# Unread 512-column matmuls ahead of the mLSTM loop and of the expert stage of a two-layer transformer kernel

## The chip, the cores and the metric

The kernel runs on one core of one Trainium2 chip. The metric is the device time of one execution in microseconds (us), smaller is better. The engines are PE (TensorE: matmuls, with its weight loads shown apart as PEld), DVE (VectorE), ACT (ScalarE), POOL (GpSimd) and SP (SyncE, here a queue of transfers).

## What is computed

The input is x of 16 sequences, 128 tokens each, 128 features. Four sublayers follow one another, each with a layer norm ahead and a residual behind:

```
x = x + attention(layernorm(x), ctx, boxes)      16 heads of 64, box bias in the logits
x = x + quantised_ffn(layernorm(x))              128 -> 512 -> 128, 8-bit steps
x = x + mlstm(layernorm(x), ctx)                 8 heads of 16
x = x + moe(layernorm(x))                        16 experts of 64, top 2, and a shared expert
```

The change lies in the last two. An mLSTM head computes, with gates `ig`, `fg` (products of q, k, v with small kernels):

```
log_D = (cumulative sums of log_sigmoid(fg), differences, lower triangle) + ig.T
D = exp(log_D - rowmax);   C = (q @ k.T / 4) * D
h = C / (max(|C.sum|, exp(-rowmax)) + eps) @ v, then an RMS norm
```

The mixture of experts takes a softmax over 16 router logits, keeps the two largest, and adds each expert's `silu(x @ g) * (x @ u) @ d` times its coefficient, and the shared expert's.

## The kernel before

The program is a row of blocks (`with nc.Block()`), each with one instruction list per engine. At a block's end every engine meets the others at a barrier: each list opens with a branch that waits for the barrier's release. Inside a block the engines meet at semaphores only. The blocks that matter:

- **the mLSTM preparation** (first block of `mlstm_phase`): PE multiplies the gates' kernels with the context (L1870), transposes the normalised x in 4 groups (L1885), finishes the gate products, transposes the gates (L1894), and after a chain of DVE, ACT and POOL steps transposes `guard` (L1897). DVE, POOL, ACT and SP then write the row sums as narrow rows `rowW` and `rowX` by transfers (L1814, L1768).
- **the mLSTM loop** (second block): for each of 16 sequences b and two groups of 4 heads, PE writes the exponents (`exponents(b)`: a mask, L1957, two matmuls of 512 columns, and eight narrow matmuls on `rowW`, `rowX`, L1965) and the scores (L1977); ACT exponentiates (L2010); DVE multiplies into `cmat` (L2041); ACT rounds it to half precision (L2015); POOL computes the low half (L1940); PE multiplies both halves with v (`values(b - 2)`, L1987). POOL also makes constants for the last stage in between (L1916 to L1931). After the loop DVE and POOL finish the sublayer (L2079 to L2100, L1946) while PE has nothing to do.
- **the expert stage** (`moe_phase`, one block, the last): DVE and ACT finish the statistics and normalise x (L1382 to L1411), PE transposes it in 4 groups of 4 (`turned(t)`, L2357) with ACT and DVE taking the halves out (L2226, L2285), PE makes the router's logits (L2362), then the products of the shared and the first routed experts (L2370) while DVE computes the router's coefficients (L2294 to L2321). From `coef_ready` on PE turns the coefficients (L2419), spreads them (L2407) and runs the experts' products and down products (L2370, L2377) to the end.

`steps["given"]` counts the square roots that ACT has delivered; the fourth is the one at the end of the mLSTM loop (L2030). The lines about the three places:

```python
            mm.then_inc(gatesT_psum, 1)
            pe.wait_ge(guard_ready, 1)
...
            pe.wait_ge(qS_in, 16 * 4 * GH)
            pe.wait_ge(qS_lo_in, 16 * 2 * GH)
            pe.wait_ge(ahead["kS_in"], 16 * 6 * GH)
            for b in range(B):
                exponents(b)
...
            mm_ = nc.tensor.matmul
            for t in range(NT):
                wait_normalised(pe, steps, 3, t)
```

Of the kernel before, what the change touches and what calls it, by code (L numbers as in the profile page):

```python
# [16 lines left out]
P = 128  # L17
# [38 lines left out]
def after(eng, sem, value):  # L56

    if isinstance(value, int) and value <= 0:
        return
    eng.wait_ge(sem, value)  # L60
# [1318 lines left out]
def aggregate(v, order, mv, bnst, rows):  # L1379

    for b in rows:
        order.add(v.bn_aggr(mv[:, b], bnst[:, b]))  # L1382
# [32 lines left out]
def wait_normalised(pe, steps, phase, t):  # L1415

    groups = B // 4 * (phase - 1) + t + 1
    pe.wait_ge(steps["dve_xn"], (4 - ACT_XN) * groups)
    pe.wait_ge(steps["act_xn"], ACT_XN * groups)
# [270 lines left out]
def mlstm_phase(nc, T, sb, scope, x_sb, ctx_sb, ctxT2, ident, identb, bnst, mv, rstd, steps, later, ahead):  # L1690
# [7 lines left out]
    RING = 3  # L1698
# [39 lines left out]
    def place(b):  # L1738

        return HALF * (b % 2) + b // 2  # L1740
# [5 lines left out]
    with ExitStack() as prep, nc.Block() as block:  # L1746
        psT = [prep.enter_context(nc.psum_tensor(f"psMT{i}", [P, 4, P], F32)) for i in range(2)]
# [11 lines left out]
        @block.sync  # L1759
        def _(sp):  # L1760
            sp.wait_ge(qhi_ready, 4)
            stack_part(sp, qS, qT2, 0, 0, qS_in)
            stack_part(sp, qS, qT2, 2, 0, qS_in, range(0, GH - 2))

            sp.wait_ge(parts_ready, NSPLIT)
            sp.wait_ge(ahead["rows_set"], 2)
            for part in range(NSPLIT):
                sp.dma_start(rows_of(rowX, part), peak3[:, part]).then_inc(peak_in, 16)  # L1768
# [94 lines left out]
        @block.tensor  # L1863
        def _(pe):
            mm_ = nc.tensor.matmul

            def gate_products(b, s, src):

                for x_part, w_part in PARTS:
                    mm = mm_(psI[:, place(b)], src[:, x_part, b],  # L1870
                             gk2[:, w_part, s].rearrange("p (k j r) -> p k r j", k=2, r=2),
                             start=(b == 0 and s == 1 and x_part + w_part == 0),
                             stop=(b == B - 1 and s == 0 and x_part == 1), skip_group_check=True)
                return mm

            pe.wait_ge(gk_ready, 1)
            for b in range(B):
                for s in (1, 2):
                    gate_products(b, s, ctxT2)
            for t in range(4):  # L1880
                wait_normalised(pe, steps, 2, t)
                if t >= 2:
                    pe.wait_ge(qlo_ready, t - 1)
                for j in range(4):
                    mm = nc.tensor.transpose(psT[t % 2][:, j], xn[:, 4 * t + j], ident[:])  # L1885
                mm.then_inc(qT_psum, 1)

            pe.wait_ge(qlo_ready, 4)
            for b in range(B):
                mm = gate_products(b, 0, qT2)  # L1890
            mm.then_inc(gate_psum, 1)
            pe.wait_ge(gates_ready, 4)
            for k in range(2):
                mm = nc.tensor.transpose(psF[:, k], gates[:, k].rearrange("p s r j c -> p (s r j c)"), ident[:])  # L1894
            mm.then_inc(gatesT_psum, 1)
            pe.wait_ge(guard_ready, 1)
            nc.tensor.transpose(psE[:], guard[:], ident[:]).then_inc(guard_psum, 1)  # L1897

    with ExitStack() as loop, nc.Block() as block:
        psA = [loop.enter_context(nc.psum_tensor(f"psMA{i}", [P, GH, P], F32)) for i in range(RING)]  # L1900
        psS = [loop.enter_context(nc.psum_tensor(f"psMS{i}", [P, GH, P], F32)) for i in range(RING)]
# [46 lines left out]
        @block.tensor  # L1948
        def _(pe):
            mm_ = nc.tensor.matmul  # L1950

            def exponents(b):

                for g in range(G):
                    n = G * b + g
                    after(pe, d_ready, n - RING + 1)
                    mm_(psA[n % RING][:], identb[:], future[:].unsqueeze(1).to_broadcast([P, GH, P]), start=True,  # L1957
                        stop=False, skip_group_check=True)
                if b == 0:
                    pe.wait_ge(peak_in, 16 * NSPLIT)  # L1960
                    pe.wait_ge(gain_in, 16 * NSPLIT)
                for j in range(GH):
                    for g in range(G):
                        at = 32 * (2 * (b % 2) + g)
                        mm = mm_(psA[(G * b + g) % RING][:, j], rowW[at:at + 2 * NSPLIT, j, b // 2],  # L1965
                                 rowX[at:at + 2 * NSPLIT, j, b // 2], start=False, stop=(j == GH - 1),
                                 skip_group_check=True)
                        if j == GH - 1:
                            mm.then_inc(a_psum, 1)

            def scores(b):

                after(pe, c_ready, G * b + 1 - RING + 1)
                for j in range(GH):
                    for g in range(G):
                        at = 64 * g
                        mm = mm_(psS[(G * b + g) % RING][:, j], kS[at:at + STACK, j, b], qS[at:at + STACK, j, b],  # L1977
                                 start=True, stop=True)
                        if j == GH - 1:
                            mm.then_inc(s_psum, 1)  # L1980

            def values(b):
                pe.wait_ge(clo_ready, G * b + G)
                after(pe, sq_ready, b - 1)
                for h in range(H1):
                    for c_part, v_part in PARTS:
                        mm = mm_(psN[b % 2][:, h], cmat2[:, b % 3, c_part, h % 2, h // 2], v2[:, v_part, b, h],  # L1987
                                 start=(h == 0 and c_part + v_part == 0), stop=(h == H1 - 1 and c_part == 1),
                                 skip_group_check=True)
                mm.then_inc(n_psum, 1)  # L1990

            pe.wait_ge(qS_in, 16 * 4 * GH)
            pe.wait_ge(qS_lo_in, 16 * 2 * GH)
            pe.wait_ge(ahead["kS_in"], 16 * 6 * GH)
            for b in range(B):
                exponents(b)
                scores(b)
                if b >= 2:
                    values(b - 2)
            values(B - 2)  # L2000
            values(B - 1)
# [31 lines left out]
        def _(dve):  # L2033
# [59 lines left out]
            def statistics(t):  # L2093
                dve.wait_ge(x_ready, t + 1)
                for b in range(4 * t, 4 * t + 4):
                    order.add(v.bn_stats(bnst[:, b], x_sb[:, b]))
# [8 lines left out]
            order.sync()  # L2105
            aggregate(v, order, mv, bnst, range(B - 4))
            statistics(3)


def moe_phase(nc, sb, scope, x_sb, ident, identb, bnst, mv, rstd, steps, later, out):  # L2110
# [9 lines left out]
    RING = 4  # L2120
# [31 lines left out]
    psY = [scope.enter_context(nc.psum_tensor(f"psEY{i}", [P, TG, P], F32)) for i in range(2)]  # L2152
# [11 lines left out]
    def turned(t):  # L2164

        return psG[t % 2][:].rearrange("p (b d) -> p b d", b=TG)
# [13 lines left out]
    with nc.Block() as block:  # L2180
        @block.sync
        def _(sp):
            for t in range(NT):
                sp.wait_ge(y_ready, t + 1)
                sp.dma_start(out[TG * t:TG * t + TG].rearrange("b s d -> s b d"),
                             x_sb[:, TG * t:TG * t + TG]).then_inc(stored, 16)
            sp.wait_ge(stored, 16 * NT)
# [161 lines left out]
        @block.tensor  # L2349
        def _(pe):  # L2350
            mm_ = nc.tensor.matmul
            for t in range(NT):
                wait_normalised(pe, steps, 3, t)
                if t >= 2:
                    pe.wait_ge(xlo_ready, t - 1)
                for j in range(TG):
                    mm = nc.tensor.transpose(turned(t)[:, j], xn[:, TG * t + j], ident[:])  # L2357
                mm.then_inc(xT_psum, 1)
            pe.wait_ge(xlo_ready, NT)
            for b in range(B):  # L2360
                for x_part, w_part in PARTS:
                    mm = mm_(psR[:, b], xT2[:, x_part, b], rw2[:, w_part], start=(b == 0 and x_part + w_part == 0),  # L2362
                             stop=(b == B - 1 and x_part == 1), skip_group_check=True)
# [112 lines left out]
```

## Time and profile before

| | us |
|---|---|
| median of 3 runs | 518.25 |
| the profiled execution, its own time | 518.86 |
| its span, first to last instruction | 517.1 |
| PE busy | 415.8 (80%) |
| DVE, ACT, POOL busy | 393.8, 360.7, 284.6 |
| mean granted TensorE clock | 0.844 |

The three runs took 518.12, 518.25 and 519.51 us. The profiled execution stands 0.61 us above their median, and 1.8 us of its time lie outside the span. A granted clock of 1.00 is 2.4 GHz and 0.50 is 1.2 GHz; these two levels are the only ones in this trace. In a timeline row the first number is the start in us from the span's start, the second the duration of the run of instructions; what stands in brackets is how long the engine had been idle and what released it.

### The profile page before, as it was taken

The page shows a single profiled execution, that of the slowest core. Times are in us where ns is not written, and L with a number is a line of the kernel's source. Part 1 is how long each engine was busy: PE and PEld are TensorE (multiplying, and loading weights), DVE is VectorE, ACT ScalarE, POOL GpSimd, SP SyncE. Part 2 cuts the span into 40 slices and gives each one's busy share as a digit, 9 for nine tenths or more (in the row PEclk, how much of TensorE's full clock was granted, in tenths as well). Part 3 has the DMA queues.
Part 4 walks back from the last instruction along what each step waited for, and adds up shares of the span by engine and source line. Part 5 has one row for each costly group of instructions (what it writes and reads, how often), then busy time and mean ns, then how long its engine had stood idle before and what let it go on. Part 6 is the DMA issues. An engine that isn't in the chain of part 4 may idle for free. (4 is left out here: it accounts for less than half of the span.)

```text
span 517.1 us, 14936 instructions
## 1 busy us (share of the span) xinstructions
PE 415.8 (80%) x5715; PEld 315.5 (61%) x5715; DVE 393.8 (76%) x942; ACT 360.7 (70%) x676; POOL 284.6 (55%) x327
## 2 busy tenths in 40 slices
PE   5337878999999999999997574553988318999996
PEld 5326767888888888988885411431544214566664
DVE  7986786898988888888987698853676787666665
ACT  3686695989898998989865387653877535654553
POOL 3442696767576777676543050135999530667562
PEclk9758998999999999999999855755555556999999
DMA  7400700000000000000000150033000000000000
GB/s 197 137 1 2 180 2 3 3 2 3 3 0 0 3 2 1 0 1 1 4 3 1 20 95 11 2 79 59 1 3 1 2 0 1 0 3 22 22 17 27
DMA packets 19251, 11.83 MB, mean 23 GB/s; under 512 B 10064, under 2 KB 17128, under 8 KB 19192
## 3 DMA queue, kind: packets, MB, share of 16 engines
q1 hardware_dynamic: 18220, 10.07, 8.5%
q0 software_dynamic: 384, 0.60, 0.6%
q8 instruction: 38, 0.62, 0.5%
q10 hardware_dynamic: 588, 0.36, 0.3%
q14 instruction: 21, 0.17, 0.1%
HBM read 6.64 MB, written 1.05 MB: 15 GB/s over the span
## 5 line engine op out<-in xcount | busy, mean ns | idle before, releaser
L852 POOL TENSOR_TENSOR gprob<-gprob 128x512 f16<-128x512 f32 x64 | 76.4, 1210 | 54.9 <-ACT gprob L1148 54.7
L1148 ACT CAST gprob<-gprob 128x512 f16<-128x512 f32 x64 | 38.0, 617 | 14.1 <-DVE gprob L1235 14.1
L2203 POOL TENSOR_TENSOR inter<-inter 128x512 f16<-128x512 f32 x30 | 34.7, 1158 | 23.7 <-ACT inter L2255 23.7
L1235 DVE SCALAR_TENSOR_TENSOR gprob<-psG,prob 128x512 f32<-128x512 f32 x64 | 41.1, 684 | 6.2 <-issue 3.8
L1227 DVE TENSOR_REDUCE negmax<-aux 128x4 bf16<-128x512 f32 x64 | 41.6, 683 | 2.1 <-PE aux L960 1.5
L2248 ACT ACTIVATE act_g<-psEG 128x512 f32<-128x512 f32 x32 | 19.1, 597 | 30.7 <-PE psEU L2370 30.2
L2333 DVE TENSOR_TENSOR prod<-act_g,psEU 128x512 f32<-128x512 f32 x32 | 22.0, 687 | 23.1 <-ACT act_g L2248 22.9
L1940 POOL TENSOR_TENSOR cmat<-cmat 128x512 f16<-128x512 f32 x32 | 37.8, 1212 | 2.2 <-ACT cmat L2015 1.9
L1129 ACT ACTIVATE qT<-aux,biasT 128x128 f32<-128x128 f32 x124 | 35.4, 372 | 4.4 <-PE aux L937 4.3
L1172 ACT ACTIVATE prob<-psS 128x512 f32<-128x512 f32 x64 | 34.9, 602 | 4.6 <-PE psS L978 4.5
L1005 PE MATMUL psV<-vx,gprob 128*128 128x65 f16 x768 | 34.3, 195 | 4.5 <-issue 2.0
L2041 DVE SCALAR_TENSOR_TENSOR cmat<-psMS,decay 128x512 f32<-128x512 f32 x32 | 20.8, 686 | 22.0 <-ACT decay L2010 21.2
L970 PE MATMUL psS<-qT,kT 64*128 64x128 f32 x512 | 36.3, 281 | 0.0
L1005 PEld LDWEIGHTS psV<-vx,gprob 128*128 128x128 f16 x768 | 29.6, 98 | 10.3 <-issue 5.5
L1018 PE MATMUL aux<-woT,attT 128*128 128x128 f32 x256 | 32.7, 280 | 1.0 <-ACT attT L1142 1.0
L970 PEld LDWEIGHTS psS<-qT,kT 64*128 64x128 f32 x512 | 31.1, 187 | 1.7
L1018 PEld LDWEIGHTS aux<-woT,attT 128*128 128x128 f32 x256 | 30.0, 192 | 1.3 <-ACT attT L1142 1.3
L2370 PE MATMUL psEG<-xTe,moe_w 128*128 128x512 f16 x108 | 30.3, 391 | 0.0
L1142 ACT COPY attT<-aux 128x512 f32<-128x512 f32 x32 | 18.7, 586 | 16.3 <-PE aux L1013 16.3
L2370 PE MATMUL psEU<-xTe,moe_w 128*128 128x512 f16 x108 | 29.9, 386 | 0.0
L1244 DVE TENSOR_TENSOR att<-psV,rsum 128x256 f32<-128x256 f32 x64 | 27.2, 425 | 3.3
L937 PE MATMUL aux<-xT,wT 128*128 (+1 forms) x372 | 26.4, 222 | 2.7 <-PEq L331 2.7
(367 smaller groups left out, 1189.7 us busy)
## 6 DMA issues: line engine op xcount, KB each, us to landing
kS<-ctxT SPq DMA_DIRECT2D x24, 64.0 KB, 2.3
out_dram<-x_sb SPq DMA_DIRECT2D x4, 256.0 KB, 2.4
qS<-qT SPq DMA_DIRECT2D x12, 64.0 KB, 2.8
raw<-in_L_xattn_Wq_dram SPq DMA_DIRECT2D x1, 512.0 KB, 10.4
raw<-in_L_xattn_Wk_dram SPq DMA_DIRECT2D x1, 512.0 KB, 6.9
raw<-in_L_xattn_Wv_dram SPq DMA_DIRECT2D x1, 512.0 KB, 7.0
raw<-in_L_xattn_Wo_dram SPq DMA_DIRECT2D x1, 512.0 KB, 6.5
w<-in_L_ffn_w_dram SPq DMA_DIRECT2D x2, 256.0 KB, 3.0
```

Of the source, the lines that this page charges most:

```text
L852: nc.gpsimd.tensor_tensor(side(gprob2[:, pair, 1], z), side(gprob[:, pair], z), side(gprob2[:, pair, 0], z), ALU.subtract).then_inc(gplo_r ...
L970: mm_(psS[odd][:, j], kT[rows_of(h), par, h // 2], qT[rows_of(h), par, h // 2], start=(j == 0), stop=False, skip_group_check=True)
L1005: mm = mm_(v[:, j * (DK + 1):(j + 1) * (DK + 1)], gprob2[:, u // 2, p_part, HG * (u % 2) + j], vx2[:, par, v_part, h], start=(j == 0 and p ...
L1018: mm = mm_(into, attT[:, c], woT[:, c], start=(c == 0), stop=(c == CH - 1))
L1129: ins = nc.scalar.activation(qT[:, par, c], frm[:, j], ACT.Identity, bias=biasT[:, c:c + 1])
L1148: nc.scalar.copy(side(gprob2[:, pair, 0], z), side(gprob[:, pair], z)).then_inc(gphi_ready, 1)
L1172: nc.scalar.activation(prob[:, u // 2, HG * (u % 2):HG * (u % 2) + HG], psS[u % 2][:], ACT.Exp, scale=DK ** -0.5 / W_UP ** 2).then_inc(pro ...
L1227: v.tensor_reduce(negmax[:, u], psM[u // 2][u % 2][:], AX.X, ALU.max, negate=True).then_inc(negmax_ready, 1)
L1235: v.scalar_tensor_tensor(out=side(gprob[:, pair], z), in0=psG[z][:], scalar=1e-6 * G_UP, in1=side(prob[:, pair], z), op0=ALU.max, op1=ALU. ...
L1940: nc.gpsimd.tensor_tensor(cmat2[:, b % 3, 1, g], cmat[:, b % 2, g], cmat2[:, b % 3, 0, g], ALU.subtract).then_inc(clo_ready, 1)
L2203: nc.gpsimd.tensor_tensor(inter2[:, ring, 1], inter[:, ring], inter2[:, ring, 0], ALU.subtract).then_inc(lo_ready, 1)
L2370: mm = mm_(banks[bank][:], w2[:, kind, w_part, e], xT2[:, x_part, TG * t:TG * t + TG], start=(w_part + x_part == 0), stop=(w_part == 1))
```

## The change

A helper `keep_clock` issues `count` matmuls of the identity with the identity, broadcast to 512 columns, into a PSUM bank that nobody reads before it is written anew. It is called on PE's list in three places: 10 between the transposes of the gates and the wait for `guard`, into `psT[0]`; 12 at the start of the loop's block, ahead of its waits, into `psS[2]`; and 34 at the start of the expert stage, into `psY[0]`, behind a wait for the fourth square root. Nothing else changes; lines behind the first place shift by one, those behind the helper by more.

```diff
@@ mlstm_phase, preparation, PE
             mm.then_inc(gatesT_psum, 1)
+            keep_clock(nc, psT[0], identb, identb, 10)
             pe.wait_ge(guard_ready, 1)
             nc.tensor.transpose(psE[:], guard[:], ident[:]).then_inc(guard_psum, 1)
@@ mlstm_phase, loop, PE
+            keep_clock(nc, psS[RING - 1], identb, identb, 12)
             pe.wait_ge(qS_in, 16 * 4 * GH)
             pe.wait_ge(qS_lo_in, 16 * 2 * GH)
@@
+def keep_clock(nc, bank, identb, data, count):
+    for n in range(count):
+        nc.tensor.matmul(bank[:], identb[:], data[:].unsqueeze(1).to_broadcast([P, 4, P]), start=True, stop=True)
@@ moe_phase, PE
             mm_ = nc.tensor.matmul
+            pe.wait_ge(steps["given"], 4)
+            keep_clock(nc, psY[0], identb, identb, 34)
             for t in range(NT):
                 wait_normalised(pe, steps, 3, t)
```

Two places of PE's list show where the new work stands. The first is the end of the preparation and the start of the loop; before:

```order
L1894 MATMUL psMF<-ident,gates 128x128 x2
L1897 MATMUL psME<-ident,guard 128x128
L1746 UNCONDITIONAL_BRANCH
L1948 UNCONDITIONAL_BRANCH
L1957 MATMUL psMA<-future,identb 128x512 x2
L1965 MATMUL psMA<-rowX,rowW 128x128 x8
L1977 MATMUL psMS<-qS,kS 128x128 x8
```

The same place of PE's list in the changed kernel:

```order
L1894 MATMUL psMF<-ident,gates 128x128 x2
L2116 MATMUL psMT<-identb 128x512 x10
L1898 MATMUL psME<-ident,guard 128x128
L1746 UNCONDITIONAL_BRANCH
L1949 UNCONDITIONAL_BRANCH
L2116 MATMUL psMS<-identb 128x512 x12
L1958 MATMUL psMA<-future,identb 128x512 x2
L1966 MATMUL psMA<-rowX,rowW 128x128 x8
L1978 MATMUL psMS<-qS,kS 128x128 x8
```

The ten stand between the gates and the guard; the twelve stand behind the loop's opening branch and ahead of the first mask.

The second place is PE's list from the end of the loop into the expert stage, with what each instruction waits for; before:

```order
L1899 UNCONDITIONAL_BRANCH
L2349 UNCONDITIONAL_BRANCH [waits barrier_Pool_Activation_PE_DVE_SP_release]
L2357 MATMUL psEG<-ident,xn 128x128 [waits act_xn,dve_xn]
L2357 MATMUL psEG<-ident,xn 128x128 x3
```

The same place in the changed kernel:

```order
L1900 UNCONDITIONAL_BRANCH
L2358 UNCONDITIONAL_BRANCH [waits barrier_Pool_Activation_PE_DVE_SP_release]
L2116 MATMUL psEY<-identb 128x512 [waits sqrt_given]
L2116 MATMUL psEY<-identb 128x512 x33
L2368 MATMUL psEG<-ident,xn 128x128 [waits act_xn,dve_xn]
L2368 MATMUL psEG<-ident,xn 128x128 x3
```

The 34 stand behind the branch that waits for the barrier, and ahead of the first transposes of the stage.

## Rows read from the trace of the kernel before

**Rows 1.** PE's busy tenths and granted clock in 40 slices of 12.9 us (page)
```profile
PE   5337878999999999999997574553988318999996
PEclk9758998999999999999999855755555556999999
```

**Rows 2.** Chosen stretches: window, its us, busy us of PE, PEld, DVE, ACT, POOL, PEclk
```profile
356.00:408.20 52.20, 44.06 (x672) 24.02 (x672) 31.81 (x66) 38.56 (x79) 48.99 (x40) 0.50 0.02 4
431.20:434.70 3.50, 3.50 (x16) 1.29 (x13) 2.94 (x8) 2.29 (x4) 0.00 (x0) 0.50 0.00 0
434.70:441.00 6.30, 6.30 (x32) 2.47 (x30) 5.85 (x16) 4.33 (x10) 0.24 (x1) 1.00 0.01 3
321.80:325.40 3.60, 3.53 (x11) 1.84 (x12) 3.56 (x6) 2.31 (x4) 0.00 (x0) 0.50 0.00 0
...
332.00:333.00 1.00, 0.00 (x0) 0.00 (x0) 0.00 (x0) 1.00 (x1) 0.00 (x0) 0.65 0.00 0
```

**Rows 3.** Chain that ended last: start, us, what; last stage, up to the coefficients
```profile
424.00 1.10 PE psEG L2357 x4
...
426.58 1.96 PE psEG L2357 x8
...
429.92 1.45 PE psEC L2362 x48
431.37 1.29 PE psEG L2370 x3
...
437.66 0.65 PE psEU L2370 x3
```

**Rows 4.** Timeline of PE around the loop's start
```profile
345.76 0.69 PE L1894 MATMUL psMF<-ident,gates 128*128 128x128 f32 x2 [0.76 <-DVE gates L1840]
351.02 0.48 PE L1897 MATMUL psME<-ident,guard 128*128 128x128 f32 x1 [4.56 <-DVE guard L1854]
356.22 1.01 PE L1957 MATMUL psMA<-future,identb 128*128 128x512 bf16 x2 [4.73 <-PEq L1746]
358.41 0.61 PE L1965 MATMUL psMA<-rowX,rowW 6*128 6x128 bf16 x8 [1.17 <-DMA rowW<-gain]
```

**Rows 5.** Timeline of POOL, start and end of the loop
```profile
356.06 3.91 POOL L1916 TENSOR_TENSOR v<-ctx_sb,v 128x2048 f16<-128x2048 f32 x1 [3.60 <-SPq L1899]
361.08 2.27 POOL L1940 TENSOR_TENSOR cmat<-cmat 128x512 f16<-128x512 f32 x2 [1.12 <-ACT cmat L2015]
...
405.07 2.27 POOL L1940 TENSOR_TENSOR cmat<-cmat 128x512 f16<-128x512 f32 x2 [0.36 <-ACT cmat L2015]
```

**Rows 6.** Groups of POOL and of ACT in the loop, 361 to 407.4 us
```profile
L1940 POOL TENSOR_TENSOR cmat<-cmat 128x512 f16<-128x512 f32 x32 | 37.8, 1212 | 2.2 <-ACT cmat L2015 1.9 <-POOL spread L1931 0.2
L2010 ACT ACTIVATE decay<-psMA 128x512 f32<-128x512 f32 x30 | 16.3, 596 | 2.0 <-PE psMA L1965 2.0
```

**Rows 7.** Timeline from the fourth square root to the first transposes of the stage
```profile
411.01 0.31 ACT L2030 ACTIVATE tmp<-tmp 128x128 f32<-128x128 f32 x1 [1.19 <-DVE tmp L2087]
...
421.21 0.38 DVE L1382 BATCH_NORM_AGGREGATE mv<-bnst 128x2 f32<-128x6 f32 x4 [0.32 <-PEq L1899]
424.00 1.94 PE L2357 MATMUL psEG<-ident,xn 128*128 128x128 f32 x8 [15.78 <-ACT xn L1411]
425.74 0.69 DVE L2285 TENSOR_TENSOR xTe<-psEG,xTe 128x512 f16<-128x512 f32 x1
```

**Rows 8.** Timeline of PE, four f32 transposes at granted clock 0.50 and at 1.00
```profile
323.55 1.06 PE L1679 MATMUL psFT<-ident,xf 128*128 128x128 f32 x4
327.10 0.60 PE L1679 MATMUL psFT<-ident,xf 128*128 128x128 f32 x4
```

**Rows 9.** Timeline, from the router's chain on DVE to the first coefficients
```profile
440.33 0.29 DVE L2319 CAST coef<-prob 128x256 bf16<-128x256 f32 x1
440.87 0.63 PE L2419 MATMUL psEY<-identb,coef 128*48 128x128 bf16 x8
440.98 0.60 ACT L2248 ACTIVATE act_g<-psEG 128x512 f32<-128x512 f32 x1 [0.74 <-PE psEU L2370]
```

## Prediction

> **What bounds the kernel now.** I read the page's 40 slices first. The reader is to see two things in [rows 1]: PE is nearly full from slice 35 on, at full clock, and in the slices before (about 336 to 434 us) the granted clock is at its half level, 0.50 or 1.2 GHz, the mLSTM loop among them. So the question is where the half clock lies on the path that sets the end.
>
> In the loop it does not. The busy time by stretches [rows 2] has POOL at 49.0 of 52.2 us. The group of POOL's 32 low halves [rows 6] has 2.2 us of idle time ahead of its members in all, 1.12 us of it before the first one at 361.08; the last ends at 407.3 [rows 5]. From its first input on POOL runs in one piece, about 46 us, whatever PE's clock. What the loop's end needs is that this first input comes early.
>
> At the end it does. The chain that ended last [rows 3] goes, in the expert stage, through the first transposes on PE (424.00), the router's logits (429.92) and the products. Up to 434.7 the clock is 0.50, then 1.00 [rows 2]. The difference per instruction stands in the chain: three 512-column products take 1.29 us at half and 0.65 us at full clock, 0.43 and 0.216 us each. These are my prices for the added matmuls.
>
> **When may the new matmuls start?** This decides the sign. Each list opens with a branch that waits for a barrier of all five engines. The trace shows it works: POOL's first work in the loop, L1916, has no wait in the code, and yet POOL stands idle for 3.60 us and starts it at 356.06, released by another queue's branch [rows 5]. DVE starts the expert stage at 421.21, 0.32 us after its last work of the loop's block and released by PE's branch [rows 7]. PE passed its own at the same moment, so the 12 start at about 356.2, where the first mask stood [rows 4], and the 34 at about 421.2. They do not start at 408.2, when PE went idle, nor at 411.3, when the fourth square root came [rows 7]: that wait is long fulfilled when PE reaches it.
>
> **The 10.** They start where the transposes of the gates end, 346.2 to 346.45, and take 10 x 0.427 = 4.3 us at the half clock, until 350.7 at most. The transpose of guard started at 351.02 [rows 4]. Cost 0; their cover is the gate chain on DVE and ACT, with 0.3 us to spare, and were it gone, guard would be late by what they overrun. They may raise the clock for a moment; PE then has one transpose and 4.7 us of nothing, and I expect 0.50 again at 356.
>
> **The 12.** At the half clock they take 12 x 0.427 = 5.1 us. Of PE's time before, 1.17 us ahead of L1965 was spent waiting for the transfer of rowW, which landed at about 358.4 [rows 4]. Then the masks, 0.85 us, and 0.09 us: L1965 starts at 356.2 + 5.1 + 0.94 = 362.3 in place of 358.41, 3.85 us late, if the clock stays at half. It will rise on the way. When? The trace shows two rises under dense 512-column work: after 3.5 us (431.2 to 434.7) and after 3.6 us (321.8 to 325.4) [rows 2]; in the loop, with its narrower matmuls, it did not rise at all [rows 2]. So 3.5 us is the early bound, never the late one; I take 4.5, nearer the rises, since nothing says that my matmuls start as luckily as those two. Then 10.5 of the 14 matmuls (12 and the two masks) run at half, 3.5 at 0.216: L1965 at 356.2 + 4.5 + 0.76 + 0.09 = 361.5, 3.1 us late. Narrow matmuls at full clock give back 0.15. POOL's first input is late by that: **+2.95 us** (bounds +2.45 and +3.85). POOL has one idle stretch of 1.12 us before it, but it is idle because it waits for this very input, and its 3.9 us for L1916 are over at 359.97 either way.
>
> **The loop at full clock.** Worth little, since POOL runs through: at most what it waited for ACT behind its first one, 2.2 - 1.12 = 1.1 us, and ACT's own waits for PE are 2.0 us in all [rows 6], mostly beside POOL's work. I take 0, bound -1.1.
>
> **The 34.** 4.5 us at half are 10.5 of them, the other 23.5 take 5.1 us: from 421.2 to 430.8. The first transposes could have started at 424.00 [rows 7], so PE is 6.8 us late. It gets back what the clock gives on the path. Transposes: four f32 ones take 1.06 us at half and 0.60 at full clock [rows 8]. Before, 1.10 (PE) + 0.6 (ACT) + 0.7 (DVE), then eight transposes 1.96, then ACT and DVE again, 5.92 us in all up to L2362 [rows 3], with DVE's step in [rows 7] and ACT's between the two; at full clock, 0.60 + 0.6 + 0.7, then 0.62, 0.6, and two DVE steps of 0.7 with their gaps, 4.6 us. Gain 1.3. The logits are 48 matmuls of 16 columns at some 28 ns, held by their weight loads: gain 0. **The products behind them would save 1.7 us on PE** (3.3 us of them ran at half, 431.4 to 434.7 [rows 2, 3]), but this gain is covered: DVE's chain for the coefficients starts with the logits (431.4 [rows 3]), takes 9.2 us and ends at 440.62 [rows 9], and L2419 waits for it at 440.87; it has no matmul in it. Here DVE is late next. Only ACT's second gate step, which stood 0.25 us ahead of the copy of the coefficients [rows 9], goes earlier: gain 0.2. So the stage costs 6.8 - 1.3 - 0.2 = **+5.3 us** (at 3.5 us to the rise: 34 matmuls end at 430.3, +4.8; at 6 us: 431.5, +6.0). From 441 on the clock was full before [rows 2], so nothing more comes.
>
> **Sum.** 2.95 + 5.3 = +8.25 us, bounds +7.2 and +9.85. The profiled execution took 518.86, which makes 527.1; against the median of 518.25 it is **526.5 us**, 1.6% slower.
>
> A rule weighed against it: my 1.3 us of transposes rest on [rows 8], where they speed up with the granted clock. The Trainium skill, "TensorE: Matmul & The Clock Gate", Part 4 (PE-mode transpose), says that the full clock does not engage for transposes. By it the 1.3 us would not come back and the sum would be +9.55; the trace speaks against it for these f32 transposes.
>
> **The rivals.**
> - *The clock is up already when the 12 start*, raised by the 10 and kept over the barrier. Then 12 x 0.216 and the masks end at 359.3, L1965 is 0.9 us late, less 0.15: the sum is 0.75 + 5.3 = +6.05, 524.3 us. For it: 4.3 us of dense work end 5.5 us before. Against: after its last transposes of the feed-forward stage PE idled, and the clock fell within that gap of 5 us, at 332.3 [rows 2].
> - *The transposes keep their slow time*: +9.55, 527.8 us. Against: [rows 8].
> - *The clock does not rise under this data* (identity by identity, into one bank). Then +3.85, and the 34 take 14.5 us to 435.7, with 5.9 for slow transposes and no gain: +11.7; together +15.6, 533.9 us. Against: nothing in the trace ties the rise to the data, and dense 512 columns raised it twice.
> - *The other side: PE runs past the block's end.* If the barrier did not hold PE, the 34 would start with the square root at 411.3 and end at 420.9 (4.5 us at half, 5.1 at full), before the transposes' input comes at 424.0; and the 12 would run from 351.5 to 356.6, before rowW lands. Then both cost nothing and the gains stay: -1.3 - 0.2 in the stage, -0.15 in the loop: 516.6 us. It decides if PE passes the branch more than 3 us (34) and 3.9 us (12) ahead of the other engines. For it: the wait for the fourth square root makes sense only then. Against: PE's first mask at 356.22, after 4.73 us of idling, released by its own queue's branch and 0.16 us behind POOL's first work [rows 4, 5]. Were it so for the 34 alone, +1.45: 519.7.
>
> **How the numbers follow.** Forecast 0.78; clock up early 0.06; slow transposes 0.04; no rise 0.04; past the barrier for both 0.05, for one 0.03. The likeliest gives 526.5. Its bounds make 525.4 to 528.1; the range takes in the first two rivals and half a microsecond of scatter at each end, 523.6 to 528.8, and leaves out 0.12 of named cases. A measurement of this kernel tells about 0.3% (1.5 us) from no change. Only the case past the barrier is faster (0.05). Within 0.3% lies its half (0.03). The rest is slower, 0.92.
>
> **What the profile after should show.** The 12 start at about 356.2 and the 34 at about 421.2, right behind the barrier; L1966 starts near 361.4 in place of 358.41 and POOL's first low half near 364; the loop's end on POOL moves by the same 3 us. In that trace's time (3 us on) the first transposes start near 433.8, in place of 424.0; from there to the logits it takes 4.6 us instead of 5.9; DVE's chain keeps its 9.2 us and PE waits for it by about a microsecond more than before. The clock stands at 1.00 from a point some 3.5 to 6 us into each run of new matmuls. The prediction is wrong if the 34 start before 415, if the clock is 1.00 at their start, or if POOL has idle time in the loop that goes.

## The result, and the profile after

| | before | after |
|---|---|---|
| median of the runs shown, us | 518.88 (4 runs, 518.12 to 522.06) | 526.9 (4 runs, 525.13 to 529.7) |
| profiled execution, own time, us | 518.86 | 529.7 |
| its span, us | 517.1 | 527.9 |

The changed kernel is slower: the ratio of the times is 1.0141, with a 95% interval of 1.011 to 1.0172, which is 7.3 us (5.7 to 8.9); the two medians shown, of four runs each, differ by 8.0. The prediction was 526.5 us, +8.25, in a range of 523.6 to 528.8.

The page after, granted clock in 40 slices of 13.2 us, against [rows 1]:

```profile
PEclk9867898999999999999999755767555568999999
```

More of the middle runs above half clock, and the kernel is longer. The timeline of PE after shows the three new groups and what stands behind them; it answers to [rows 4]:

```profile
348.76 0.69 PE L1894 MATMUL psMF<-ident,gates 128*128 128x128 f32 x2 [0.76 <-DVE gates L1840]
349.24 4.09 PE L2116 MATMUL psMT<-identb 128*128 128x512 bf16 x10
354.01 0.33 PE L1898 MATMUL psME<-ident,guard 128*128 128x128 f32 x1 [0.68 <-DVE guard L1854]
359.08 4.70 PE L2116 MATMUL psMS<-identb 128*128 128x512 bf16 x12 [4.73 <-PEq L1746]
363.61 0.59 PE L1958 MATMUL psMA<-future,identb 128*128 128x512 bf16 x2
364.14 0.40 PE L1966 MATMUL psMA<-rowX,rowW 6*128 6x128 bf16 x8
```

The 12 start after the same 4.73 us of idling, released by PE's branch. The timeline of POOL after, against [rows 5]:

```profile
359.06 3.91 POOL L1917 TENSOR_TENSOR v<-ctx_sb,v 128x2048 f16<-128x2048 f32 x1 [3.60 <-SPq L1900]
366.62 2.27 POOL L1941 TENSOR_TENSOR cmat<-cmat 128x512 f16<-128x512 f32 x2 [3.65 <-ACT cmat L2017]
...
410.61 2.27 POOL L1941 TENSOR_TENSOR cmat<-cmat 128x512 f16<-128x512 f32 x2 [0.34 <-ACT cmat L2017]
```

POOL waits 3.65 us for its first input in place of 1.12, and from there to the end of the last low half (412.88) it takes 46.26 us, as before (361.08 to 407.34). The group of all 32 low halves in the loop, against [rows 6]:

```profile
L1941 POOL TENSOR_TENSOR cmat<-cmat 128x512 f16<-128x512 f32 x32 | 37.8, 1211 | 4.7 <-ACT cmat L2017 4.4 <-POOL spread L1932 0.2
```

Less the 3.65 us ahead of the first, 1.05 us of idle time are left, as before (2.2 less 1.12). All of this trace stands about 3.0 us later than that of before already at L1917 (359.06 against 356.06); the first gate step on DVE, ahead of every added matmul, is late by the same 3.0 (336.41 against 333.43). From that gate step to POOL's first work of the loop's block it is 22.65 us after and 22.63 before. So starts must not be compared, only distances from a common event.

The chain that ended last, after, against [rows 3]:

```profile
426.76 9.73 PE psEY L2116 x34
436.49 0.45 PE psEG L2368 x4
...
438.42 0.64 PE psEG L2368 x4
...
441.05 1.42 PE psEC L2373 x48
442.47 1.29 PE psEG L2381 x3
```

The 34 now stand on the chain, at its head in the stage. Chosen stretches after, with the columns of [rows 2]:

```profile
426.80:431.30 4.50, 4.50 (x11) 1.59 (x12) 4.02 (x19) 3.15 (x6) 0.00 (x0) 0.50 0.00 0
431.30:441.50 10.20, 7.74 (x58) 4.38 (x57) 2.58 (x4) 2.25 (x4) 0.00 (x0) 1.00 0.00 0
441.50:445.00 3.50, 3.50 (x44) 1.83 (x41) 2.21 (x6) 1.50 (x2) 0.00 (x0) 0.51 0.02 5
445.00:451.00 6.00, 6.00 (x29) 2.36 (x27) 5.55 (x16) 5.02 (x10) 0.00 (x0) 1.00 0.00 0
```

The clock rises 4.5 us into the 34, as taken. But it falls again once, at 441.5, half a microsecond into the logits, and the first products run at half as before.

**The account by distances.** Every number is the difference of two starts (or ends) on the timelines of the profiled executions. *A*: POOL's first work of the loop's block to its first low half. *B*: from there to the end of the last low half. *C*: to DVE's first aggregate of the expert stage. *D*: to the first transposes (L2357 before). *E*: to the logits (L2362). *F*: to the turning of the coefficients (L2419). *G*: to the end.

| us | A | B | C | D | E | F | G | sum, against before |
|---|---|---|---|---|---|---|---|---|
| before | 5.02 | 46.26 | 13.86 | 2.79 | 5.92 | 10.95 | 76.24 | 0 |
| after | 7.56 | 46.27 | 13.88 | 9.57 | 4.72 | 10.77 | 76.09 | +7.8 |
| 34 alone | 4.84 | 46.29 | 13.87 | 8.93 | 4.72 | 11.84 | 76.24 | +5.7 |
| 12 alone | 7.44 | 46.28 | 13.87 | 2.79 | 5.92 | 11.53 | 76.24 | +3.0 |
| 10 alone | 5.03 | 46.28 | 13.88 | 2.79 | 5.92 | 10.86 | 76.24 | 0.0 |
| 32 ahead of the barrier | 4.84 | 46.29 | 13.88 | 2.79 | 5.71 | 11.07 | 76.25 | -0.2 |
| 68 in place of 34, alone | 5.02 | 46.27 | 13.86 | 16.25 | 4.72 | 11.63 | 76.24 | +12.9 |
| 17 in place of 34, alone | 4.85 | 46.25 | 13.88 | 5.34 | 4.72 | 10.79 | 76.10 | +0.9 |
| 32 ahead, 11 behind | 4.74 | 46.27 | 13.88 | 2.79 | 5.00 | 11.64 | 76.24 | -0.5 |
| the same and 4 + 5 in the stage | 5.12 | 46.28 | 13.89 | 2.79 | 5.00 | 10.73 | 76.09 | -1.1 |
| all of that, and 10 + 9 ahead of the loop | 4.92 | 46.26 | 13.89 | 2.79 | 5.00 | 10.72 | 76.10 | -1.4 |
| 6 in place of 12, alone | 6.21 | 46.25 | 13.87 | 2.79 | 5.92 | 10.81 | 76.11 | +0.9 |

B and C never move by more than 0.05 us. The change costs in A and D and gives back in E, F and G.

### The profile page after: what moved, and what is told of

Its sections match the earlier page's. It is cut to its first block and busy times, and to the rows that moved or that the text cites. A ratio compares the mean times of both kernels' runs of the same rounds, so it can differ in the third digit from the quotient of the medians.

```text
span 527.9 us, 15036 instructions
## 1 busy us (share of the span) xinstructions
PE 433.8 (82%) x5759; PEld 325.8 (62%) x5771; DVE 392.0 (74%) x942; ACT 361.0 (68%) x676; POOL 285.5 (54%) x327
## 3 DMA queue, kind: packets, MB, share of 16 engines
HBM read 6.64 MB, written 1.05 MB: 15 GB/s over the span
```

## The experiments

The expectations are quoted as they were written; the reference "before" is always the kernel before, run on the same chip beside each variant. The runs of it scatter by several us (517.75 to 525.34 in 30 runs of the first set), so the ratios carry intervals of 0.2% or so, and the distances in one trace each tell the parts apart more finely.

**1. The 34 alone.** The edit against the changed kernel:

```diff
-            keep_clock(nc, psT[0], identb, identb, 10)
-            keep_clock(nc, psS[RING - 1], identb, identb, 12)
```

> The 34 alone stand behind the barrier of the expert stage; the 10 and the 12 are gone. Theory (the added matmuls start only when the barrier opens, and everything behind them in the stage is late by what they overrun): first transposes 15.1 us after the stage's first DVE work instead of 2.8 after it less nothing, that is about 9.6 us after it, against 2.8 before; logits 5.5 us late, end +5.3 us (+1.0%), loop unchanged. Rival A (what was lost comes from code that moved, ahead of the mLSTM block, 3.0 us in the profiled run of the changed kernel): the same loss of some 3 us also here and in every other variant, and the 34 worth less than 5. Rival B (most of the loss comes from the loop): +2 us or less.

Measured: ratio 1.0088 (1.0065 to 1.0111), +4.6 us; by distances +5.7. PE's timeline:

```profile
422.19 9.09 PE L2114 MATMUL psEY<-identb 128*128 128x512 bf16 x34 [13.00 <-PEq L1899]
431.11 1.04 PE L2366 MATMUL psEG<-ident,xn 128*128 128x128 f32 x8
...
435.83 1.45 PE L2371 MATMUL psEC<-rw,xTe 128*128 128x16 f16 x48 [1.40 <-DVE xTe L2292]
437.13 1.44 PE L2379 MATMUL psEG<-xTe,moe_w 128*128 128x512 f16 x3
```

PE starts the 34 at 422.19, in the same instant as DVE its first aggregate (422.19), released by its branch: the barrier holds it. The transposes are 6.1 us late, 0.7 less than expected, since the clock rose 3.2 us into the 34, and the stretch from them to the logits (E) is 1.2 us shorter. F is 0.9 us longer than before, which I had not expected: the clock fell at 435.7 and stayed at half for 6.8 us, as the stretches show:

```profile
425.50:435.60 10.10, 7.87 (x43) 4.22 (x41) 3.50 (x9) 2.73 (x6) 0.00 (x0) 1.00 0.00 0
435.70:442.40 6.70, 6.57 (x61) 3.22 (x62) 4.67 (x13) 2.77 (x4) 0.00 (x0) 0.50 0.01 2
```

With so many products at half clock PE is clearly the last: DVE's last cast for the coefficients ended at 446.53, and their turning (L2428) starts at 447.68, right behind PE's products.

**2. The 12 alone** (the 10 and the 34 with its wait taken out).

> The 12 alone at the start of the loop's block. Theory: the first narrow exponents start 2.4 to 3.9 us later relative to POOL's first work of the block, POOL's first low half 2.5 to 3.7 us later, and the loop's end is late by the same; end +2.5 to +3.7 us (+0.6%). Rival (the loop absorbs it, since PE at full clock makes the first iterations shorter): end within 1 us of before, with POOL's idle time ahead of its first low half made up behind it.

Measured: ratio 1.0045 (1.0024 to 1.0066), +2.3 us. A is 7.44 against 5.02, +2.4, and B 46.28: the loop absorbs nothing. POOL's timeline:

```profile
357.94 3.91 POOL L1916 TENSOR_TENSOR v<-ctx_sb,v 128x2048 f16<-128x2048 f32 x1 [3.60 <-SPq L1899]
365.38 2.27 POOL L1940 TENSOR_TENSOR cmat<-cmat 128x512 f16<-128x512 f32 x2 [3.53 <-ACT cmat L2016]
367.85 2.28 POOL L1940 TENSOR_TENSOR cmat<-cmat 128x512 f16<-128x512 f32 x2 [0.20 <-ACT cmat L2016]
```

The wait of 3.53 us is the loss; the wait behind it is 0.20 as before. POOL's first low half was expected 2.5 to 3.7 us later; +2.4 lies just under that, since the clock rose 3.7 us into the 12. By distances the whole is +3.0, for in this execution F is 0.6 us longer: the clock came up only at 440.2, late in the products. That is not the 12's doing, as the table of F below shows.

**3. The 10 alone** (the 12 and the 34 with its wait taken out).

> The 10 alone, between the gates' transposes and the guard's. Theory: covered by the gate chain, 0.0 us. Rival A (moved code ahead of the mLSTM block costs 3 us in any variant): +3 us. Rival B (the matmuls delay the guard by their tail or slow DVE, ACT or POOL by writing PSUM beside them): +0.3 to +1 us, and the guard's transpose starts later than 17.6 us after the first gate product.

Measured: ratio 0.9997 (0.9981 to 1.0014). No distance moves by 0.1 us. It also settles rival A: its L1917 starts at 357.22, and over all the traces that first work of the loop's block starts between 355.27 and 359.06, with no tie to what was added. From the first gate step on DVE (L1822) to that work it is 22.61 to 22.65 us in all twelve traces, so this scatter arises ahead of every added matmul. The 3.0 us by which the changed kernel's profiled execution was late there belong to that execution, the slowest of its four runs (529.7 us against a median of 526.9). The stretches show what the 10 do to the clock:

```profile
347.40:350.30 2.90, 2.90 (x8) 1.06 (x7) 0.62 (x3) 1.96 (x4) 1.53 (x4) 0.50 0.91 253
350.40:353.70 3.30, 1.13 (x5) 0.33 (x3) 3.02 (x9) 1.40 (x2) 1.93 (x5) 1.00 0.72 133
353.80:430.00 76.20, 48.01 (x688) 27.05 (x688) 48.50 (x130) 45.61 (x92) 54.44 (x44) 0.50 0.03 5
```

They raise it for 3.4 us in which PE has 1.1 us of work, and it is gone before the barrier opens at 357.2.

**4. 32 ahead of the barrier, none behind it.** The same matmuls at the end of PE's list of the loop's block; the 10, the 12 and the 34 are gone:

```diff
             values(B - 1)
+            pe.wait_ge(steps["given"], 4)
+            keep_clock(nc, psS[RING - 1], identb, identb, 32)
```

> 32 matmuls stand at the end of PE's list of the loop's block, behind the wait for the fourth square root and so ahead of the barrier; none behind it, and neither the 10 nor the 12. Theory: they run from 411.4 to about 420.7 in the time of the profile before, in the shadow of DVE and POOL, so they cost 0; the clock is up when they end. The first transposes then come 3.3 us after the last of them. If the clock holds over that gap, the logits are 1.3 us earlier and the end 1.3 to 1.5 us earlier (516.8); if it falls within the gap, 0.0. Either way no loss. Rival (added matmuls of this size cost what they cost wherever they stand, since they load memory or the array beside the other engines): +2 us or more, with DVE's and POOL's steps of 410 to 421 us longer.

Measured: ratio 0.9995 (0.9977 to 1.0013), no difference. PE's timeline and the stretch of the fall:

```profile
410.79 8.49 PE L2116 MATMUL psMS<-identb 128*128 128x512 bf16 x32 [3.16 <-ACT tmp L2032]
```

```profile
423.00:424.00 1.00, 0.56 (x5) 0.60 (x6) 1.00 (x6) 1.00 (x4) 0.00 (x0) 0.96 0.00 0
424.00:434.00 10.00, 7.72 (x70) 4.71 (x69) 6.67 (x17) 5.04 (x10) 0.00 (x0) 0.50 0.01 2
```

They start with the square root, finish ahead of the barrier and cost nothing: C is 13.88, so they slow neither DVE nor POOL. The price of the 34 was their place, not their kind. They gain nothing either: PE has no work from 419.3 to 423.44, and the clock falls 0.5 us into the transposes.

**5. 68 in place of 34, alone.**

> As with the 34 alone, but 68 of them behind the barrier of the expert stage. Theory (each matmul beyond the rise of the clock costs its full-clock spacing on the path): the first transposes start 34 x 0.216 = 7.3 us later than with 34, that is 16.3 us after the stage's first DVE work (8.93 with 34, 2.79 before); transposes to logits 4.72; end about +12.5 us against before (+2.4%). Rival (the stage's start is held by something else, the cost is a step and not a slope): the same time as with 34.

Measured: ratio 1.0238 (1.0207 to 1.027), +12.4 us. D is 16.25 against 8.93: 34 more matmuls, 7.32 us, 0.215 each. The slope is the full-clock spacing.

**6. 17 in place of 34, alone.**

> 17 of them in the same place. Theory: 17 matmuls end 5.5 to 7.3 us after the stage's first DVE work, depending on when the clock rises; first transposes then 5.5 to 7.3 us after it in place of 2.79, so +2.7 to +4.5, of which the transposes give back 1.2 if the clock is up: end +1.5 to +4.5 us (+0.3% to +0.9%). Rival (17 fit in the gap, as the idle time of 15.8 us ahead of the transposes seems to say): no loss, -1.3 us.

Measured: ratio 1.0013 (0.9994 to 1.0032), unclear against 0; by distances +0.9, with D +2.55 and E -1.2. D lies 0.2 us under the band expected, since the clock rose 3.4 us into the 17 (its timeline: 17 matmuls in 5.50 us), and the end is under its band of +1.5 to +4.5 too. The 15.8 us of idle time ahead of the transposes [rows 7] do not hold even 17.

**7. 32 ahead, 11 behind the barrier.** Against experiment 4:

```diff
             pe.wait_ge(steps["given"], 4)
+            keep_clock(nc, psY[0], identb, identb, 11)
             for t in range(NT):
                 wait_normalised(pe, steps, 3, t)
```

> 32 ahead of the barrier as in the run with 32 alone, and 11 behind it, to hold the clock from 421.2 to the first transposes. In the run with 32 alone the clock fell 0.5 us after the first transpose. Theory: the 11 run at full clock (2.4 us), the first transposes start 2.8 us after the stage's first DVE work as before, the transposes take 4.7 us in place of 5.9, and the logits are 1.2 us early; the end is -1.2 us (-0.2%), less what is lost if the clock falls in the sparse transposes and the products run at half clock behind DVE's chain (0 to 1 us). Rival (the clock falls in spite of it, or the 11 overrun): 0 or above.

Measured: ratio 0.9971 (0.9947 to 0.9994), -1.5 us; by distances -0.5. PE's timeline:

```profile
422.74 2.53 PE L2116 MATMUL psEY<-identb 128*128 128x512 bf16 x11 [1.15 <-PEq L1899]
425.52 1.06 PE L2368 MATMUL psEG<-ident,xn 128*128 128x128 f32 x8 [0.25 <-ACT xn L1411]
427.89 1.23 PE L2368 MATMUL psEG<-ident,xn 128*128 128x128 f32 x8 [1.30 <-DVE xTe L2294]
430.52 1.45 PE L2373 MATMUL psEC<-rw,xTe 128*128 128x16 f16 x48 [1.40 <-DVE xTe L2294]
```

D is 2.79: the 11 fit. E is 5.00, 0.9 us less than before, and not 4.7 as expected and as behind the 34: here DVE is still normalising x until 427.1 and takes the first group's half out only then (its L1402 takes the 3.16 us from 423.98), and PE waits 1.30 us for it in place of 1.06. In this execution the clock fell at 429.9, with PE waiting 1.3 and 1.4 us between and behind the transposes, and F was 11.64, which took 0.7 us of the gain back.

**8. The same, and fills inside the stage.**

```diff
             for t in range(NT):
                 wait_normalised(pe, steps, 3, t)
+                if t == 2:
+                    keep_clock(nc, psU[0], identb, identb, 4)
                 if t >= 2:
                     pe.wait_ge(xlo_ready, t - 1)
...
                 mm.then_inc(xT_psum, 1)
+            keep_clock(nc, psU[0], identb, identb, 5)
             pe.wait_ge(xlo_ready, NT)
```

> As the run before, and 4 more matmuls ahead of the third group of transposes and 5 more ahead of the wait for the logits' input, in PE's idle times there of 1.06 and 1.4 us. Theory: they fit at full clock (0.9 and 1.1 us), the clock stays at 1.00 from the loop's end to the kernel's end, so that transposes to logits stay 4.7 us and logits to coefficients 10.7 to 10.95 us in every run: end -1.3 us or a little more against before, and the lowest spread of all. Rival (fills within the stage delay the real matmuls behind them): transposes to logits 5.2 us or more, no gain.

Measured: ratio 0.998 (0.9958 to 1.0002), unclear; by distances -1.1. PE's timeline and the clock from the loop's end to the kernel's:

```profile
425.38 1.07 PE L2370 MATMUL psEG<-ident,xn 128*128 128x128 f32 x8 [0.25 <-ACT xn L1411]
426.29 1.04 PE L2116 MATMUL psEU<-identb 128*128 128x512 bf16 x4
427.65 1.32 PE L2370 MATMUL psEG<-ident,xn 128*128 128x128 f32 x8 [0.33 <-DVE xTe L2294]
428.81 1.24 PE L2116 MATMUL psEU<-identb 128*128 128x512 bf16 x5
430.38 1.37 PE L2376 MATMUL psEC<-rw,xTe 128*128 128x16 f16 x48 [0.33 <-DVE xTe L2294]
```

```profile
415.70:441.00 25.30, 21.75 (x146) 10.21 (x144) 21.14 (x75) 11.77 (x21) 4.18 (x4) 1.00 0.00 1
441.00:517.00 76.00, 71.61 (x661) 45.72 (x660) 47.40 (x70) 39.34 (x71) 44.00 (x38) 1.00 0.05 15
```

PE still waits 0.33 us for DVE behind each fill, so the fills hold nothing up, and the clock is at 1.00 from 415.7 to the end. All products run at full clock, and F is only 0.22 us shorter than before. What takes the rest of the gain is in the timeline of the products:

```profile
433.19 1.28 ACT L2238 ACT_TABLE_LOAD   x1
...
434.98 0.58 ACT L2244 COPY sh_u<-psEU 128x512 f32<-128x512 f32 x1
435.61 0.82 PE L2384 MATMUL psEG<-xTe,moe_w 128*128 128x512 f16 x3 [1.26 <-ACT sh_u L2244]
...
440.70 0.29 DVE L2328 CAST coef<-prob 128x256 bf16<-128x256 f32 x1
441.11 0.63 PE L2433 MATMUL psEY<-identb,coef 128*48 128x128 bf16 x8
```

Most of it goes to ACT: the products have two pairs of banks, and PE, with both full, waits 1.26 us until ACT has read the first pair, which it does only after the router's exponential and a table load. The end of the products then meets DVE's chain, whose last cast ends at 440.99, 0.12 us ahead of L2433. So it is shown that the gain of the products is covered, by ACT first and by DVE's chain at the end.

**9. Everything on the near side.** Experiment 8, and on the mLSTM side the 10 as in the change and 9 in place of the 12:

```diff
             mm.then_inc(gatesT_psum, 1)
+            keep_clock(nc, psT[0], identb, identb, 10)
             pe.wait_ge(guard_ready, 1)
             nc.tensor.transpose(psE[:], guard[:], ident[:]).then_inc(guard_psum, 1)
+            keep_clock(nc, psT[0], identb, identb, 9)
```

> As the run with the fills in the expert stage, and on the mLSTM side the 10 as in the change and 9 in place of the 12, on the near side of the barrier, right behind the transpose of guard; none at the start of the loop's block. Theory: the 9 run from 351.5 to about 355.4 in the time of the profile before, under the transfers of rowX and rowW and ahead of the barrier (355.9), and cost nothing, so POOL's first low half comes 4.7 to 5.1 us after its first work of the block as before (7.4 to 7.6 with the 12); the loop from there takes 46.3 us as ever, also if its first 5 us run at full clock. End as in the run before, -1.2 us, perhaps 0.15 better. Rival A (a loop that starts at full clock is faster): loop under 46.0 us. Rival B (the 9 make PE late at the barrier): first work of the block later than 22.65 us after the first gate step on DVE.

Measured: ratio 0.9953 (0.9933 to 0.9973), 2.4 us faster than the kernel before, the best of all; by distances -1.4. PE's timeline:

```profile
351.92 0.33 PE L1898 MATMUL psME<-ident,guard 128*128 128x128 f32 x1 [0.82 <-DVE guard L1854]
352.08 2.11 PE L2118 MATMUL psMT<-identb 128*128 128x512 bf16 x9
357.13 0.92 PE L1959 MATMUL psMA<-future,identb 128*128 128x512 bf16 x2 [2.95 <-PEq L1746]
359.21 0.61 PE L1967 MATMUL psMA<-rowX,rowW 6*128 6x128 bf16 x8 [1.15 <-DMA rowW<-gain]
```

The 9 cost nothing: A is 4.92, and L1967 waits for rowW as ever. They also bring nothing: the clock was up and held over the barrier, and fell at 357.3, with the masks. The rival in which they make PE late at the barrier is out: from the first gate step on DVE to the first work of the block it is 22.65 us. The loop was at half all through, so whether a whole loop at full clock is shorter was not tried; in the changed kernel 6 us of it were at full clock, of which the last 3.3 lie in B, and left B at 46.27.

**10. 6 in place of 12, alone.**

> 6 in place of 12 at the start of the loop's block, nothing else. Theory: 6 x 0.427 = 2.6 us and the masks 0.94 from 356.2, so the first narrow exponents start at 359.7 in place of 358.4, and POOL's first low half +1.2 to +1.4 us; the first 1.2 us of added matmuls are covered by the transfer of rowW. End +1.3 us (+0.25%). Rival (a slope from the first matmul on, no cover): half of what the 12 cost plus the cover, about +2.4 us less the part at full clock.

Measured: ratio 1.0017 (0.9995 to 1.0038), unclear against 0; A is 6.21, +1.2 us. The transfer of rowW covers the first part, as expected.

## Why the prediction was right

The time and the main mechanism came out. Three readings inside it did not, and they are named where they stand: the earliest rise of the clock, what the coefficients wait for, and a clock that stays up.

**The barrier decides the sign: shown.** The 12 and the 34 start with the other engines' first work of the block, in each of the traces; 32 of them on the near side cost 0.0 (experiment 4). The rival in which PE runs past the block's end is out.

**The 10, cost 0: shown** (experiment 3). That they may raise the clock for a moment and that it is at half again at the barrier is what the traces of after and of experiment 3 have.

**The 12, +2.95: measured +2.5** in the changed kernel and +2.4 alone; the rise came 4.0 and 3.7 us into them, not 4.5.

**The loop at full clock, 0: measured 0** over its first 6 us, of which 3.3 lie behind POOL's first low half; POOL's idle time behind that one is 1.05 us in all, 1.1 before. A whole loop at full clock was not tried.

**The 34, +6.8 to the first transposes: measured +6.78** (D). That the two agree so closely is luck: 4.5 us to the rise was a choice between bounds, and in the same stage the rise came after 3.2 us in the 34 alone (+6.1) and in the 68, and after 3.4 in the 17. These are under the 3.5 us that the prediction held for the early bound. The slope past the rise is 0.215 us each (experiment 5).

**The transposes, -1.3: measured -1.2.** This is also the measurement on the rule I had weighed: eight f32 transposes take 1.04 us at full clock behind the 34, and 1.94 at half [rows 7]. By the Trainium skill, "TensorE: Matmul & The Clock Gate", Part 4 (PE-mode transpose), they would not have sped up; the traces say that these f32 transposes do.

**The coefficients, -0.2: measured -0.33, of which 0.18 was put at nothing.** The prediction has L2419 wait for DVE's chain already before. The chain that ended last, before, has PE's products there, and DVE's last cast had ended at 440.62 [rows 9]:

```profile
440.29 0.66 PE psEU L2370 x3
...
440.98 0.60 ACT act_g L2248
441.57 0.47 ACT coefT L2243
```

So PE was last by a little, and faster products gain until DVE's chain is last: F goes from 10.95 to 10.77, and to 10.73 in experiment 8, where L2433 starts 0.12 us behind the cast. This is the 0.18. The microsecond that PE was to wait more for DVE isn't there. The 0.2 foretold for ACT's second gate step stand in G: the copy of the coefficients starts 0.44 us behind the turning after (452.27 against 451.83) and 0.60 before (441.47 against 440.87), and G is 0.15 shorter. That nearly all of the products' gain is covered was right, but by ACT first, with the 1.26 us of experiment 8.

**The clock from the rise on, 1.00: missed.** It fell again near the end of the transposes or in the logits in after, in the 34, the 17 and the 68 alone and in experiment 7. What that costs can be read from all twelve traces, put in order of how long the clock was at half within F:

| | us at half within F | F, us |
|---|---|---|
| experiments 8 and 9 | 0 | 10.73, 10.72 |
| after, 17 alone | 3.5 | 10.77, 10.79 |
| 6 alone, 10 alone | 4.3, 4.6 | 10.81, 10.86 |
| before | 4.8 | 10.95 |
| 32 ahead | 5.1 | 11.07 |
| 12 alone, 68 alone, 32 and 11 | 6.0 to 6.1 | 11.53, 11.63, 11.64 |
| 34 alone | 6.6 | 11.84 |

Up to about 4.5 us the other engines cover nearly all of it; with more at half clock PE is last. The last stage is untouched in before, the 10, the 12 and the 6 alone, and F is 10.81 to 11.53 there, by when the clock happened to rise. So the 10.77 in the changed kernel's one trace is a lucky draw; with the same stage the 34 alone had 11.84.

Sum of the parts in the profiled execution: 2.5 + 6.8 - 1.2 - 0.2 - 0.15 = +7.8, for +8.25 predicted and +7.3 (5.7 to 8.9) by the ratio. The 3.0 us by which that execution was late ahead of all this are not the change's (experiment 3).

What stays open: what, of PE's idle time in the transposes and the transposes themselves, goes with the fall of the clock behind them. Filling the idle time held it (experiment 8), but that also adds other work, so the two were not told apart. And the ratios of experiments 7 and 9 are 1 us better than their distances. The part of the kernel ahead of them scatters by more than that, and F differs between executions with an untouched last stage too, so a distance against its one trace can be some tenths off; no run separates the two.

## What to carry to other kernels

Work that is to keep an engine's clock up must stand where the engine really is idle: look for the wait that ends the idle time, and if it is a barrier, put the work ahead of it. Behind the barrier 2.8 us were free of an idle time of 15.8, and each further 512-column matmul cost its 0.43 us of the end at half clock and 0.22 at full. And before paying for a higher clock, ask what waits for the sped-up work: here POOL ran through the loop, and ACT and DVE covered most of the products, so a clock that was up throughout the last stage was worth 0.9 us of the 5.9 us from the transposes to the logits, and 0.4 us behind them.

## What was not expected of the hardware

- The clock fell again in the middle of the expert stage, 5.0 us after the last of the 34 in after (436.5 to 441.5) and 4.4 us in the 34 alone (431.3 to 435.7), although PE had all 16 transposes in between; and it came back 3.4 to 6.8 us later, under the same work. Logits to coefficients (F) took 10.77 to 11.84 us with it, under the same instructions.
- A raised clock held over a barrier: in experiment 9 it was up from 350.5 to 357.2, the last 3.0 us ahead of the loop's masks idle, and it fell in the first masks of the loop.
- The rise came between 3.2 and 4.5 us into the 12, 17, 34 or 68 in the traces of the changed kernel and of experiments 1, 2, 5 and 6, and 2.9 to 3.3 us into the 32 ahead of the barrier (experiments 4, 7, 8 and 9), with no tie to their number.
